# Third chunk of the scan turned term by term, and a second layer whose third output group joins only the first two input tiles

### Which function is being tuned?

```python
dA_cumsum = jnp.exp(jnp.flip(jnp.cumsum(jnp.flip(dA_shift, axis=1), axis=1), axis=1))
xs = jnp.cumsum(dB_u * dA_cumsum, axis=1) / (dA_cumsum + 1e-12)
y = jnp.einsum('bldn,bln->bld', xs, C)          # a sum over the 16 states n
return y + u * D                                # then @ W_out + b_out

h = s0 * _conn_dense(k0, jnp.concatenate([x, -x], axis=-1))   # 256 -> 1024, weights +1 or -1
h = jax.nn.relu(h) * 2
h = s1 * _conn_dense(k1, h)                                   # 1024 -> 1024
h = jax.nn.relu(h) * 2
h = s2 * _conn_dense(k2, h)                                   # 1024 -> 256
```

### What does the change do?

Chunk 2's four terms are turned directly, eight matmuls, where GpSimd's two sums took four; they stand after chunk 1's parts and before chunk 3's terms, and no longer between chunk 3's third and fourth term. GpSimd makes sums for chunks 0 and 1 only. In the second layer the third output group (tiles 4 and 5) is added for `c` = 0 and 1 beside the first two groups; its other six input tiles follow when the first two groups are done.

```diff
-            for c in range(CH - 1):
+            for c in range(CH - 2):
 
                 pool.wait_ge(sig["terms_ready"], c + 1)
                 pool.wait_ge(sig["term_ready"], (NCH - 1) * (c + 1))
                 pool.tensor_tensor(parts_of_y[c][:], terms[c][:, 0:2], terms[c][:, 2:4], ALU.add) \
...
             numerators(3)
             turn_parts(1)
+            pe.wait_ge(sig["term_ready"], (NCH - 1) * (CH - 1))
+            pe.wait_ge(sig["terms_ready"], CH - 1)
             for n in range(NCH):
-                if n == NCH - 1:
-                    turn_parts(2)
+                turn_and_add(terms[CH - 2][:, n, :])
+            for n in range(NCH):
                 if n < NCH - 1:
                     pe.wait_ge(sig["term_ready"], (NCH - 1) * (CH - 1) + n + 1)
...
                     pe.wait_ge(sig["h_lo"], group + 1)
-                for i in range(3):
+                for i in range(3 if c < AHEAD else 2):
                     for j in range(H2_GROUPS[i][1]):
                         last = second_layer(i, j, c, c == 0 and j == 0)
                     if c == FC - 1:
                         last.then_inc(sig["h_summed"], 1)
+            for c in range(AHEAD, FC):
+                for j in range(H2_GROUPS[2][1]):
+                    last = second_layer(2, j, c, False)
+            last.then_inc(sig["h_summed"], 1)
             for i in range(3, len(H2_GROUPS)):
```

More of the change, by code:

```diff
@@ L196, in perceiver_block @@
         inv_w = [inv_w0, inv_w1, inv_w2, inv_w3]
-        parts_of_y = in_ctxT([("ahead", [P, DC, F], F32)] + [(f"part{c}", [P, 2, D], F32) for c in range(CH - 1)])[1:]
+        parts_of_y = in_ctxT([("ahead", [P, DC, F], F32)] + [(f"part{c}", [P, 2, D], F32) for c in range(CH - 2)])[1:]
         yT = sb("yT", [P, DC, P])
@@ L227, in perceiver_block @@
         GROUPS = H1_GROUPS + H2_GROUPS
+        AHEAD = 2
         H1_BANK, H2_BANK = [0, 1, 2, 3, 4], [5, 6, 0, 1, 2]
```

### Where does the old version spend its time?

One profiled execution on the slowest core, in us unless ns is written; L12 is line 12 of the kernel. 1 busy time (PEld: TensorE's weight loads), 2 busy tenths in 40 slices (PEclk: granted clock), 3 DMA queues, 4 the chain that ended last, 5 costly groups with the idle time before them and its releaser, 6 DMA issues.

```text
span 95.9 us, 1786 instructions; the slowest of 8 cores (94.4 to 95.9 us)
## 1 busy us (share of the span) xinstructions
PE 86.6 (90%) x641; PEld 72.1 (75%) x641; DVE 63.8 (67%) x152; ACT 57.3 (60%) x137; POOL 37.5 (39%) x53
## 2 busy tenths in 40 slices
PE   4978699968999959999999999989989999999980
PEld 1327688947899959999979875554759878999960
DVE  1360295598987749889967625579799952781861
ACT  5200260856578599986999903349999912833720
POOL 3000389980532799992000340089850720000000
PEclk9999999999999999999999999999999999999999
DMA  1499999999999657710000000000000000000001
GB/s 43 59 333 265 320 289 301 364 356 322 238 346 338 159 47 194 280 62 7 0 0 0 0 0 0 0 0 0 0 7 0 3 0 0 0 7 0 0 0 55
DMA packets 4168, 10.54 MB, mean 110 GB/s; under 512 B 576, under 2 KB 1472, under 8 KB 3648
## 3 DMA queue, kind: packets, MB, share of 16 engines
q1 hardware_dynamic: 4160, 10.43, 36.2%
HBM read 10.30 MB, written 0.13 MB: 109 GB/s over the span
## 4 chain that ended last, share of the span: by engine, by line
PE 73%; DVE 12%; DMA 6%; issue 3%; ACT 3%; SPq 0%; DVEq 0%
PE ps L409 24%; PE ps L701 8%; DMA wq<-in_wq 6%; PE ps L401 6%; PE ps L626 5%; PE ps L402 5%; PE ps L494 4%; DVE qk_lo L985 4%; PE ps L608 4%; PE ps L536 4%; PE ps L727 3%; PE ps L642 3%; DVE terms L1109 2%; DVE probs L1001 2%; PE ps L478 2%
## 5 line engine op out<-in xcount | busy, mean ns | idle before, releaser
L761 ACT ACTIVATE probs<-ps,neg_max 128x257 f32<-128x257 f32 x16 | 7.7, 481 | 6.7 <-DVE neg_max L992 6.7
L1018 DVE SCALAR_TENSOR_TENSOR zT<-last_probs,rows,ps 128x256 f32<-128x256 f32 x16 | 7.0, 477 | 3.5 <-PE ps L409 3.5
L752 ACT CAST qk_hi<-ps 128x512 fp32r<-128x512 f32 x8 | 4.1, 603 | 6.9 <-PE ps L451 6.9
L409 PE MATMUL ps<-pT_hi,ctx_hi 128*128 128x256 f32 x32 | 6.7, 290 | 1.4 <-issue 1.4
L416 PE MATMUL ps<-idle 128*128 128x512 bf16 x19 | 6.8, 488 | 1.2 <-DVE idle L935 1.2
L626 PE MATMUL ps<-driven,tri_b 128*128 128x256 f32 x32 | 7.5, 381 | 0.5 <-DVE driven L1102 0.5
L701 PE MATMUL ps<-h,w 128*128 128x256 f32 x64 | 7.6, 278 | 0.0
L701 PEld LDWEIGHTS ps<-h,w 128*128 128x128 f32 x64 | 7.4, 188 | 0.1
L626 PEld LDWEIGHTS ps<-driven,tri_b 128*128 128x128 f32 x32 | 5.9, 190 | 2.0 <-issue 1.3
L409 PE MATMUL ps<-ctxT_hi,qk_hi 128*128 128x258 f32 x32 | 7.2, 306 | 0.2 <-DVE qk_lo L985 0.2
L1008 DVE TENSOR_TENSOR pT_lo<-ps,pT_hi 128x256 fp32r<-128x256 f32 x16 | 6.0, 416 | 1.6 <-ACT pT_hi L771 1.5
(11 more groups left out here) (163 smaller groups left out, 230.5 us busy)
## 6 DMA issues: line engine op xcount, KB each, us to landing
ctxT_raw<-in_ctxT SPq DMA_DIRECT2D x4, 258.0 KB, 10.2
wq<-in_wq SPq DMA_DIRECT2D x2, 512.0 KB, 7.7
wkT<-in_wk SPq DMA_DIRECT2D x2, 512.0 KB, 8.2
ctx_raw<-in_ctx SPq DMA_DIRECT2D x4, 256.0 KB, 11.2
wv<-in_wv SPq DMA_DIRECT2D x1, 1024.0 KB, 13.5
wo<-in_wo SPq DMA_DIRECT2D x1, 1024.0 KB, 16.6
k<-in_k SPq DMA_DIRECT2D x1, 1024.0 KB, 18.6
a_rows<-in_a_rows SPq DMA_DIRECT2D x1, 1024.0 KB, 10.7
```

The lines of the kernel that those rows point to most:

```text
L409: last = pe.matmul(dst, lhs[i](k), rhs[j](k), start=(n == 0), stop=(n == 5))
L761: last = act.activation(probs[u % PB][:, gi, 0:SK], bank(2 * (u % 2) + gi, SK), ACT.Exp, bias=neg_max[:, u % PB, gi:gi + 1], accum_out=row ...
L1018: last = dve.scalar_tensor_tensor(zT[:, c, half * H // 2:(half + 1) * H // 2, b * L:(b + 1) * L], last_probs[u % 2][:].rearrange("p (h q) ...
```

### What were the times without the change?

| | |
|---|---|
| time, median of 3 runs | 97.74 us (97.64 to 97.89) |
| the profiled execution | 97.71 us |
| its span on the slowest core | 95.9 us (the eight cores: 94.4 to 95.9) |
| PE busy | 86.6 us, 90% of the span |
| DVE busy | 63.8 us, 67% |
| ACT busy | 57.3 us, 60% |
| POOL busy | 37.5 us, 39% |
| granted clock | 1.000 on the slowest core |

### What was expected?

The prediction took TensorE to set the end, with the ScalarE and VectorE chain its third layer waits on. Its terms, 0.12 - 0.87 + 0.1 = -0.65 us, gave 97.1 us, from 96.75 to 97.6.

### Faster or slower?

The kernel now needs 0.68% less time.

The changed kernel takes 97.15 us (median of 15 runs; the kernel before 97.76 us in the runs beside it). The ratio is 0.9932, 95% interval 0.9911 to 0.9952: 0.66 us faster by the ratio (97.76 x 0.0068), 0.61 by the medians. The ratios in this document leave out the few executions in which a core ran several us longer at a lower clock (100.43 us before, 100.59 after); the medians have them in. The profiled execution took 97.03 us, its slowest core 95.2 us.

A forecast was written before the change was run, and what follows sets the result against it.

The forecast's parts named there:

- 0.87 us of waiting in the third layer: Third layer: 14 loads take 2.50 us, at 0.116 each 1.63; the 0.87 us waiting for low parts nearly all goes.
- the last group's chain, free of a queue, just ahead of the need: Third layer: the last output group's ScalarE and VectorE work, with no queue before it, ends just before TensorE needs it.
- Turning the scan's third chunk by eight matmuls in place of four: Scan's turns: last term turned at 78.13 instead of 78.01, filled gaps paying for most extra turns; cost 0.12 us.
- 0.116 us a matmul without a gap: Second layer: its 64 matmuls run at 0.116 us each with no wait between them, and their number stays.
- input tiles were to be needed sooner: Second layer: tile 2 comes up at 84.17, before its low part ends at 84.24; price allowed, 0.1 us.

### Why was the prediction right, and where its terms were off?

The prediction was 97.1 us, between 96.75 and 97.6, and the kernel takes 97.15. The main cause of the 0.66 us: the second layer's first two output groups are complete after the 34th and 36th of 64 matmuls instead of the 44th and 46th, ScalarE and VectorE take them out 1.1 us sooner, and the third layer no longer waits for low parts. It took 2.23 us from its first weight load to the final operation instead of 3.04. With the new order of matmuls kept and only the two signals given after the 44th and 46th matmul again, the kernel took the old time (ratio 1.0002, 0.9972 to 1.0033) and the third layer 3.03 us. With the second layer's part of the change alone the ratio was 0.9929.

- The prediction let nearly all of 0.87 us of waiting in the third layer go. 0.81 went, and no wait is left. The size is a little off since the prediction took 0.116 us for a load (14 of them are 1.62 us, where it wrote 1.63); without waits the third layer's 16 loads stand 0.119 apart ((1.98 - 0.19) / 15).
- It put the last group's chain, free of a queue, just ahead of the need, and that held. The group's low part ends 1.57 us after the third layer's first load; the load that reads it comes at 90.26 + 14 x 0.119 = 91.93, 0.1 us after the end at 91.83. Before, ScalarE came to this group's sums only 0.68 us after that first load, since it was busy with older groups; now 0.31, and the chain takes 1.26 us instead of 1.76.
- Turning the scan's third chunk by eight matmuls in place of four was to cost 0.12 us on the path. It cost 0.10: ScalarE waits 2.06 us instead of 1.97 for the turned sums, and with only the scan's turns changed it waits 2.07. The rest of the four extra matmuls (4 x 0.108 = 0.43) fills gaps in which TensorE had waited for terms, and the turns of terms begin some 0.04 us sooner after those of the pair sums, as the first of them no longer waits for the last chunk. This half of the change is a small loss: the full change and the second layer's part alone differ by it in the trace, not measurably in the times.
- The second layer was taken to run at 0.116 us a matmul without a gap, and input tiles were to be needed sooner, for 0.1 us. This step failed: it was wrong in kind, not only in size. The second layer took 7.43 instead of 7.42 us, and the 0.116 is a mean with a wait in it: most loads stand 0.113 us apart, and at tile 2 TensorE waits 0.15 us, in both kernels. Tile 2 is asked for after twelve loads in both, because the first two input tiles still go to six output tiles; only tiles 4 and 6 are asked for sooner. With the wait at tile 2 behind it, tile 4's first load comes at 85.28 in the trace of the changed kernel, when its low part has ended at 85.16. In the view by stretches, weight loads of the second layer around the wait at tile 2, before and then after (stretch, length, busy, number, granted clock, and DMA share and rate):

```profile
84.10:84.45 0.35, 0.28 (x4) 1.00 0.00 0
```

```profile
84.16:84.51 0.35, 0.27 (x4) 1.00 0.17 47
```

  The loading of weights is idle for 0.07 to 0.08 us there in both. A load is shown with 0.19 us and so overlaps the next: the two starts around the idle time are 0.26 us apart (before) and 0.27 (after) instead of 0.113, which makes the 0.15 lost. The prediction charged to the change what the kernel before already paid. Without the two tiles ahead the charge would have been real: TensorE then lost 0.6 us at tiles 1 and 2, 0.46 more than before, and the gain shrank to 0.36 us by the trace (ratio 0.9941, 0.9912 to 0.997, by the times).

The three terms -0.81, +0.10, +0.01 make -0.70 where the prediction had -0.87, +0.12, +0.10 = -0.65. The two larger misses, 0.06 too much gain and 0.11 too much price, nearly cancel, so the closeness of the sum flatters it.

### What carries over to other kernels?

When a stage's last results go through a chain on other engines, look at when the first results could enter that chain: finishing two of five groups ten matmuls sooner, with the total unchanged, was worth 0.81 us because the chain, not the matmuls, had been last. Split off just so much work that the inputs still come in time (here two tiles ahead cost nothing and none ahead cost 0.46 us; one was not tried). Before a changed order is charged for a wait, count the matmuls ahead of it in both orders, and look at the gaps between single loads and not at their mean: the wait may have been there already, hidden in the mean.

### What did the runs show of the hardware?

The spacing of weight loads with 256-column matmuls was not one number at a granted clock of 1.00: in the second layer 0.113 us on most cores (6.35 / 56 for the 56 loads after the wait without tiles ahead), and 0.119 in the third layer. The 0.116 that the second layer shows on average is the 0.113 with the wait of 0.15 us in it. On a few cores (8 of the 48 in the six profiles, two of them in the kernel before and none after the change) the second layer took about 0.2 us longer, 7.64 instead of 7.42 to 7.44 in the kernel before (core 1, 82.10 to 89.74), with the same order of instructions and the same granted clock of 1.00 in that stretch: its loads stand 0.118 apart. What sets the spacing was not tried.
